# First attention of a two-layer kernel: values projected for two head groups at once, groups unrolled, a written-out order of steps

## The chip, the cores and the metric

The kernel runs on one core of a Trainium2 chip. The metric is the device time of one execution in microseconds. Before the change it is 834.58 us (median of 3 runs, 834.52 to 836.31).

## What is computed

Two transformer layers over 1024 tokens of width 256. The first layer normalises the input and adds to it a causal attention and a feed-forward block whose weights are looked up in a table of 16 values. The second layer is another attention and a mixture of experts; the change does not touch it.

```python
q = (x @ wq).reshape(b, t, H, HD)          # B, T = 2, 512 in the source; here x is 1 x 1024 x 256
k = (x @ wk).reshape(b, t, HKV, HD)        # H = 16 query heads, HKV = 4 key heads, HD = 128
v = (x @ wv).reshape(b, t, HKV, HD)
k = jnp.repeat(k, N_REP, axis=2)           # 4 query heads share one key head and one value head
v = jnp.repeat(v, N_REP, axis=2)
...
scores = scale * jnp.einsum('bhqd,bhkd->bhqk', q, kc)
scores = jnp.where(mask[None, None], -jnp.inf, scores)
...
out = _chunked_attention(q, k, v)          # softmax over the keys, times the values
return out @ wo

w = lut[idx]                               # the feed-forward weights, 3 matrices of 688 x 256
x = x + _L0_attn_ref(xn, ...) + _L0_ffn_ref(xn, ...)
```

## The kernel before, in words

Every fp32 product of the first layer is made of three products of fp32r parts: a tensor `a` is kept as `ah` (ScalarE copies it out of PSUM with rounding) and `al` (VectorE subtracts `ah` from the PSUM value), and TensorE adds `ah.bh + ah.bl + al.bh` (`mm3`, all matmuls carry the helper's line L1196). So each product costs three matmuls, one ScalarE copy and one VectorE subtraction for each bank of 512 columns.

The first attention runs over four groups `g`, each with one key head, one value head and four query heads. The first three are iterations of a hardware loop (`Fori`) on TensorE, ScalarE and VectorE; the fourth is written behind it. In a group every engine walks the same list of steps `STEPS`, made by `attention_steps()`, and does what a step asks of it, each engine in its own order:

- `S u h`: scores of query tile `u` (128 queries, `(u+1)*128` keys) for as many heads as fit in two PSUM banks (4, 4, 2, 2, 1, 1, 1, 1 heads for u = 0 to 7, 22 score steps in a group). Each head takes three matmuls for each chunk of up to 512 keys, and one of `maskb` against `identb` that adds the causal mask on the last 128 keys. 640 keys are chunks of 512 and 128.
- `M`: VectorE's minimum over the keys (L940). `E`: ScalarE's exponential into `prob` (L701), one for each head, with its sum.
- `T u j`: TensorE turns the four heads' 128 x 128 block j of the probabilities into one of two PSUM banks (L1314, 4 instructions); ScalarE copies it to `pth` (L715), VectorE makes `ptl` (L953). There are 36 such blocks, and 8 entries `T u u+1` that turn the reciprocal of the sums. A bank is free again when `ptl` is made, so at most two blocks are on their way.
- `V u j`: three matmuls of 512 columns of the turned block against `vh`, `vl`. After the last one VectorE scales the result into `on` (L962), and GpSimd splits that into `oh` and `ol` (L578, L580).
- `O u`: 12 matmuls of 256 columns with the output weights; VectorE adds them to `acc` (L966).
- `P c`: the ten chunks of the next group's keys and queries (6 matmuls of 512 columns each; `kh`, `kl`, `qh`, `ql`), in slots 23 to 29 of 30. `N 0`, `N 1`: this group's values, each 24 matmuls of 128 columns, in slot 2.
- `L n`: one of 32 look-ups in a group on VectorE, a compare (`hit`, L890) and a multiply-add into `w0` (L899).

In the last group `P` steps with even numbers are `W` steps instead: ScalarE and VectorE split finished feed-forward weights into `w0h`, `w0l`. The feed-forward block behind the fourth group cannot begin before four of the six pieces are split.

GpSimd also splits the weights of the next group's projections in one piece of 1536 columns (`split_qkv`: `wq_h` L561, `wq_l` L563) ahead of unit 5's `oh`. `S 0` of a group waits until all ten chunks have their lower part, and the first `T` waits until both value chunks passed VectorE, because VectorE's queue has them ahead of the reciprocal.

Of the kernel before, what the change touches and what calls it, by code (L numbers as in the profile page):

```python
# [5 lines left out]
ALU = mybir.AluOpType  # L7
# [6 lines left out]
AX_X = mybir.AxisListType.X  # L14

P = 128
# [11 lines left out]
QKV = (HG + 2) * HD0  # L28
# [51 lines left out]
PROJECT_AT = (23, 24, 24, 25, 26, 26, 27, 28, 28, 29)  # L80
VALUES_AT = 2

LOOK_UPS = "001111111111111111111111222220"
O_AFTER = 2


def attention_steps():

    turned, weighed, last = ([[] for _ in range(SLOTS)] for _ in range(3))
    for u in range(TT):  # L100
        entries = [*range(u), u + 1, u]
        for n, j in enumerate(entries):
            q = SCORE_NO[(u, HG - heads_at_once(u))] + 2 + n // 2
            turned[q].append(("T", u, j))
            if j <= u:
                weighed[q + 1].append(("V", u, j))
        last[min(q + 1 + O_AFTER, SLOTS - 1)].append(("O", u))
    slots = []
    entry = 0
    for n in range(SLOTS):  # L110
        slot = []
        for k in range(max(len(turned[n]), len(weighed[n]))):
            slot += turned[n][k:k + 1] + weighed[n][k:k + 1]
        look_ups = [("L", entry + k) for k in range(int(LOOK_UPS[n]))]
        entry += len(look_ups)
        scored = SCORES[n - 1:n] if n else []
        slot = ([("M", *s) for s in scored] + slot[:1] + [("E", *s) for s in scored] + slot[1:2] + look_ups
                + slot[2:] + (last[n] if n < SLOTS - 1 else []) + [("P", c) for c, s in enumerate(PROJECT_AT) if s == n]
                + (last[n] if n == SLOTS - 1 else []) + [("S", *s) for s in SCORES[n:n + 1]])
        if n == VALUES_AT:  # L120
            slot = slot[:1] + [("E", *scored[0]), ("N", 0), ("N", 1)] + [s for s in slot[1:] if s[0] != "E"]
        slots.append(slot)
    assert entry == 2 * LUT
    return [step for slot in slots for step in slot]


STEPS = attention_steps()
ENTRY_NO = {(s[1], s[2]): n for n, s in enumerate([s for s in STEPS if s[0] == "T"])}
BLOCK_NO = {(s[1], s[2]): n for n, s in enumerate([s for s in STEPS if s[0] == "V"])}
ENTRY_AT = {n: key for key, n in ENTRY_NO.items()}  # L130
FIRST_ENTRY = [ENTRY_AT[min(n for n, key in ENTRY_AT.items() if key[0] == u)] for u in range(TT)]

# [5 lines left out]
def two_layers(nc, x, wqkv0, wo0, lut, idx0, w1, router, shared, wg1, wu1, wd1, pick, out):  # L138
    ctx = ExitStack()
    with ctx:  # L140
# [25 lines left out]
        acc = keep.tile("acc", [P, TT, D], F32)  # L166
        xn = keep.tile("xn", [P, TT, D], F32)
        xh = keep.tile("xh", [P, KT, T], F32R)
# [29 lines left out]
        vh = ra.tile("vh", [P, TT, P], F32R)  # L198
        vl = ra.tile("vl", [P, TT, P], F32R)
        qh = ra.tile("qh", [P, HG, T], F32R)  # L200
        ql = ra.tile("ql", [P, HG, T], F32R)
        wq_st = ra.tile("wq_st", [P, KT, QKV], F32)
        wq_h = ra.tile("wq_h", [P, KT, QKV], F32R)
        wq_l = ra.tile("wq_l", [P, KT, QKV], F32R)
# [88 lines left out]
        s_x, s_wq, s_wo = sem("s_x"), sem("s_wq"), sem("s_wo")  # L293
        s_const, s_wsplit, s_wosplit = sem("s_const"), sem("s_wsplit"), sem("s_wosplit")
# [36 lines left out]
        PJ = 12  # L331
        PQK = PJ - HALVES
        CHUNKS = [("k", 0), ("k", 1)] + [("q", h, c) for c in range(2) for h in range(HG)] + [("v", 0), ("v", 1)]

        def steps(more):


            kept = [st for st in STEPS if more or st[0] != "P" or st[1] in (0, 2, 4, 6)]
            return [("W", st[1] // 2) if st[0] == "P" and not more else st for st in kept]

        def projection_bank(c):
            return c % 4 if c < PQK else (O_BANK, Y_BANK)[c - PQK]

# [103 lines left out]
        def unit_scores(i, h):  # L447

            s = 2 * (SCORE_NO[(i, h)] % 2)
            n = heads_at_once(i)  # L450
            return ps[:, s:s + 2, :].rearrange("p b n -> p (b n)")[:, 0:n * score_stride(i)].rearrange(
                "p (h k) -> p h k", h=n)[:, :, 0:causal_width(i)]
# [29 lines left out]
        def _(sp):  # L482
            for t in range(TT):
                sp.dma_start(acc[:, t, :], x[t * P:(t + 1) * P, :]).then_inc(s_x, 16)
            sp.dma_start(wq_st[:], wqkv0[0]).then_inc(s_wq, 16)
# [3 lines left out]
            for g in range(1, G):  # L489

                sp.wait_ge(s_wsplit, 2 * g)
                sp.dma_start(wq_st[:], wqkv0[g]).then_inc(s_wq, 16)
# [48 lines left out]
        def _(pool):  # L541
# [15 lines left out]
            def split_qkv(g):  # L557
                pool.wait_ge(s_wq, 16 * g + 16)
                if g > 0:
                    pool.wait_ge(pj, PJ * g)  # L560
                pool.tensor_copy(wq_h[:], wq_st[:]).then_inc(s_wsplit, 1)  # L561
                pool.wait_ge(s_wsplit, 2 * g + 1)
# [1097 lines left out]
```

## Time and profile before

| | |
|---|---|
| median of 3 runs | 834.58 us |
| the profiled execution | 842.95 us, of which 841.1 us span |
| granted clock of TensorE, mean | 0.967 |
| four groups of the first attention | 41.4 to 504.8 us of the span |
| TensorE busy | 743.5 us, 88% |
| VectorE busy | 606.3 us, 72% |
| ScalarE, GpSimd busy | 401.7 us, 156.6 us |

Busy time of TensorE is the time in which a matmul is under way. Matmuls overlap, so the time that one costs in a dense stretch is read from start to start, and not from its length. Engine names in the rows: PE is TensorE, PEld its weight loads, DVE VectorE, ACT ScalarE, POOL GpSimd. `<-` after an idle time names what ended it.

### The profile page before, as it was taken

The page shows a single profiled execution, that of the slowest core. Times are in us where ns is not written, and L with a number is a line of the kernel's source. Part 1 is how long each engine was busy: PE and PEld are TensorE (multiplying, and loading weights), DVE is VectorE, ACT ScalarE, POOL GpSimd, SP SyncE. Part 2 cuts the span into 40 slices and gives each one's busy share as a digit, 9 for nine tenths or more (in the row PEclk, how much of TensorE's full clock was granted, in tenths as well). Part 3 has the DMA queues.
Part 4 walks back from the last instruction along what each step waited for, and adds up shares of the span by engine and source line. Part 5 has one row for each costly group of instructions (what it writes and reads, how often), then busy time and mean ns, then how long its engine had stood idle before and what let it go on. Part 6 is the DMA issues. An engine that isn't in the chain of part 4 may idle for free.

```text
span 841.1 us, 12833 instructions
## 1 busy us (share of the span) xinstructions
PE 743.5 (88%) x4560; PEld 536.8 (64%) x4564; DVE 606.3 (72%) x1104; ACT 401.7 (48%) x820; POOL 156.6 (19%) x114
## 2 busy tenths in 40 slices
PE   1889999989899799899899968996988889999997
PEld 1678777878678678677787756885753444343334
DVE  6458898678988598987688893557456778686703
ACT  1445554454454464553545632253543345656684
POOL 6012411222310231312131112607110000000000
PEclk9999999999999999999999987997997999999999
DMA  6000010000100100000000004300994000000001
GB/s 203 0 30 2 1 39 1 26 28 0 38 0 0 42 12 0 0 0 0 1 1 1 1 1 110 91 1 1 194 184 74 1 2 1 2 1 3 1 2 51
DMA packets 10725, 24.12 MB, mean 29 GB/s; under 512 B 1784, under 2 KB 3832, under 8 KB 10544
## 3 DMA queue, kind: packets, MB, share of 16 engines
q1 hardware_dynamic: 10208, 21.09, 10.2%
q0 software_dynamic: 464, 2.38, 1.5%
q8 instruction: 26, 0.43, 0.2%
q14 instruction: 27, 0.22, 0.1%
HBM read 21.56 MB, written 4.19 MB: 31 GB/s over the span
## 4 chain that ended last, share of the span: by engine, by line
PE 61%; DVE 21%; issue 9%; ACT 8%; DMA 1%; SPq 1%; DVEq 0%; ACTq 0%
PE ps L1196 53%; PE ps L1314 6%; DVE low L1073 4%; DVE ptl L953 3%; DVE w L899 3%; DVE nmin L940 3%; ACT pt L822 2%; DVE hit L890 2%; ACT pth L715 2%; ACT prob L701 1%; DVE on L962 1%; DVE ql L919 1%; PE ps L1211 1%; DVE w0l L926 1%; ACT xact L800 1%
## 5 line engine op out<-in xcount | busy, mean ns | idle before, releaser
L701 ACT ACTIVATE prob<-ps,nmin 128x128 f32<-128x128 f32 (+7 forms) x128 | 94.3, 741 | 90.4 <-DVE nmin L940 89.5
L953 DVE TENSOR_TENSOR ptl<-ps,pth 128x512 fp32r<-128x512 f32 x144 | 98.2, 682 | 31.7 <-ACT pth L715 30.5
L715 ACT ACTIVATE pth<-ps 128x512 fp32r<-128x512 f32 x144 | 84.8, 596 | 66.8 <-PE ps L1314 66.8
L899 DVE SCALAR_TENSOR_TENSOR w<-hit,lut_sb,w 128x576 bf16 (+1 forms) x128 | 115.0, 898 | 1.2 <-DVE hit L890 0.5
L1073 DVE TENSOR_REDUCE low<-ps 128x1 f32<-128x512 f32 (+3 forms) x192 | 95.0, 550 | 26.2 <-PE ps L1196 25.9
L822 ACT ACTIVATE pt<-ps 128x512 f32<-128x512 f32 (+3 forms) x192 | 85.6, 494 | 54.0 <-PE ps L1196 53.0
L578 POOL CAST oh<-on 128x512 fp32r<-128x512 f32 x32 | 36.9, 1152 | 378.6 <-DVE on L962 378.6
L940 DVE TENSOR_REDUCE nmin<-ps 128x1 f32<-128x640 f32 (+6 forms) x88 | 90.0, 1023 | 19.0 <-PE ps L1196 19.0
L1314 PE MATMUL ps<-ident,prob 128*128 128x128 f32 x576 | 89.4, 281 | 14.6 <-DVE ptl L953 13.0
L1314 PEld LDWEIGHTS ps<-ident,prob 128*128 128x128 f32 x576 | 66.2, 143 | 33.0 <-DVE ptl L953 22.2
L1196 PE MATMUL ps<-pth,vh 128*128 128x512 f32 x144 | 69.3, 481 | 5.9 <-DVE ptl L953 5.8
L1196 PE MATMUL ps<-ks,qs 96*128 96x512 bf16 (+3 forms) x192 | 59.8, 340 | 6.5 <-DVE low L1073 5.4
L1196 PE MATMUL ps<-kh,qh 128*128 128x512 f32 (+3 forms) x192 | 61.6, 375 | 3.5 <-DVE ql L919 3.5
L1196 PE MATMUL ps<-qs,ks 99*128 99x512 bf16 (+3 forms) x192 | 59.2, 333 | 3.8 <-DMA qs<-rows 1.5
L1196 PE MATMUL ps<-maskb,identb 128*128 128x128 bf16 x256 | 58.6, 232 | 0.0
L1196 PE MATMUL ps<-pth,vl 128*128 128x512 f32 x144 | 57.5, 399 | 0.0
L1196 PE MATMUL ps<-ptl,vh 128*128 128x512 f32 x144 | 57.1, 396 | 0.0
L1196 PE MATMUL ps<-kl,qh 128*128 128x512 f32 (+3 forms) x192 | 57.0, 351 | 0.0
L1196 PE MATMUL ps<-kh,ql 128*128 128x512 f32 (+3 forms) x192 | 56.8, 350 | 0.0
L890 DVE TENSOR_SCALAR hit<-idxb 128x576 bf16<-128x576 bf16 x128 | 50.8, 397 | 0.1
L1196 PEld LDWEIGHTS ps<-qs,ks 99*128 99x128 bf16 x192 | 18.1, 98 | 46.9 <-ACT pt L822 32.9
L580 POOL TENSOR_TENSOR ol<-on,oh 128x512 fp32r<-128x512 f32 x32 | 41.6, 1299 | 2.6
(221 smaller groups left out, 1627.9 us busy)
## 6 DMA issues: line engine op xcount, KB each, us to landing
wq_st<-wqkv SPq DMA_DIRECT2D x4, 768.0 KB, 4.3
qs<-scratch SPq DMA_DIRECT2D x24, 128.0 KB, 10.7
ks<-scratch SPq DMA_DIRECT2D x24, 128.0 KB, 12.7
idx_st<-idx SPq DMA_DIRECT2D x4, 576.0 KB, 3.7
wo_st<-wo SPq DMA_DIRECT2D x4, 512.0 KB, 3.3
acc<-x SPq DMA_DIRECT2D x8, 128.0 KB, 2.4
w_st<-w SPq DMA_DIRECT2D x1, 1024.0 KB, 10.6
out<-acc SPq DMA_DIRECT2D x4, 256.0 KB, 2.2
```

Source lines behind the costliest of these rows:

```text
L578: pool.tensor_copy(oh[:, u % 2, :], on[:]).then_inc(osplit, 1)
L580: pool.tensor_tensor(ol[:, u % 2, :], on[:], f32(oh[:, u % 2, :]), ALU.subtract).then_inc(osplit, 1)
L701: ins = act.activation(prob[:, i % 2, h, 0:causal_width(i)], unit_scores(i, h0)[:, k, :], ACT.Exp, scale=-1.0, bias=nmin[:, i % 2, h:h + 1 ...
L715: act.activation(pth[:, b % PT_RING, :], src, ACT.Copy).then_inc(tr_h, 1)
L822: act.activation(pt1[:, n % PT1_RING, 0:q1 - q0], ps[:, n % AHEAD, 0:q1 - q0], ACT.Exp, scale=-1.0).then_inc(b_e, 1)
L890: dve.tensor_scalar(hit[:, n % 2, :], idxb[:, cols], float(n // 2), None, ALU.is_equal).then_inc(s_piece, 1)
L899: dve.scalar_tensor_tensor(out=piece, in0=hit[:, half, :], scalar=lut_sb[:, j:j + 1], in1=piece, op0=ALU.mult, op1=ALU.add).then_inc(s_pie ...
L940: dve.tensor_reduce(nmin[:, i % 2, h:h + n], unit_scores(i, h), AX_X, ALU.min).then_inc(nm, 1)
L953: dve.tensor_tensor(ptl[:, b % PT_RING, :], ps[:, T_BANK + m % 2, :], f32(pth[:, b % PT_RING, :]), ALU.subtract).then_inc(tr_l, 1)
L1073: dve.tensor_reduce(dst, ps[:, bank:bank + -(-width // BANK), :].rearrange("p b n -> p (b n)")[:, 0:width], AX_X, ALU.min).then_inc(a_min, 1)
L1196: return pe.matmul(out_, l, r, start=first, stop=last, skip_group_check=True, **kw)
L1314: ins = pe.transpose(o, src, ident[:])
```

## The change

1. Values. `wv` leaves the group's weights and comes for two groups at once (`wv_st`, 256 columns for each half of the model width). Groups 0 and 2 project the values of their pair in four `N` steps of 12 matmuls with 256 columns; groups 1 and 3 have no `N` step. `vh`, `vl` hold two groups; `vl` lies where `xn` was.
2. The loop over groups is written out; semaphore counts are constants.
3. `attention_steps()` no longer makes the order: two texts do, `EVEN` for groups 0 and 2 and `ODD` for 1 and 3. In both all engines still walk one list. The next tile's scores stand ahead of turns of the tile before, look-ups are spread otherwise, and the reciprocal is a step `R` of its own.
4. Scores of 640 keys are two halves of 320 in two banks; VectorE's minimum and ScalarE's exponential read both.
5. For tiles 0 and 1 the heads in one bank share one mask matmul (512 and 256 columns wide) where each had its own.
6. GpSimd splits the query and key weights in five pieces of 256 columns (2 x 128), one behind each of the units 1 to 5; TensorE waits for each piece. Waits are narrower: `S` of a group's first tile waits for chunk 8 and the third score step for chunk 9; `P 0` no longer waits for all exponentials of the group.

```diff
-PROJECT_AT = (23, 24, 24, 25, 26, 26, 27, 28, 28, 29)
-LOOK_UPS = "001111111111111111111111222220"
...
+EVEN = """
+M00 L S00
+E00 L R0 S10
+M10 N0 E10 E20 M20 M22 S20
+T01 T00 N1 R1 S22
+S30
+T10 E22 V00 N2 R2 T12 V10 T11 T20 M30 N3 M32 S32
...
+V72 V73 T75 T76 O6 L L L L P5 T78 T77 V74 V75 L P6 V76 V77 L P7 P8 P9 O7 L
+"""
+ODD = """
+E00 S00
+M00 M10 L R0 S10
+S20
+L E10 R1 M20 T01 T00 E20 S22
+M22 T10 E22 V00 L R2 T12 S30
...
+T73 T74 V71 O6 L V72 V73 L L T75 T76 V74 P5 T78 L T77 P6 V75 V76 V77 P7 P8 L P9 O7 L
+"""
...
+        def score_chunks(i):
+            w = causal_width(i)
+            return [(0, w // 2), (w // 2, w // 2)] if BANK < w < BANK + 2 * P else key_chunks(i)
...
-            def group(g, last):
-                split_wo(g)
-                for u in range(TT):
-                    if u == 5 and not last:
-                        split_qkv(g + 1)
-                    unit_split(g, u)
+            def group(g):
+                split_wo(g)
+                for u in range(TT):
+                    unit_split(g, u)
+                    if g < G - 1 and 1 <= u <= QK_PIECES:
+                        split_qk(g + 1, u - 1)
+                    if g < G - 1 and g % PAIR == 1 and u == 0:
+                        split_wv(g // PAIR + 1)
...
                 if chunk[0] == "v":
-                    first = True
-                    for a in range(4):
-                        tok = slice((chunk[1] * 4 + a) * P, (chunk[1] * 4 + a + 1) * P)
-                        o = bank[:, a * P:(a + 1) * P]
-                        w = slice((HG + 1) * P, (HG + 2) * P)
+                    pe.wait_ge(s_wvsplit, 2 * (g // PAIR) + 2)
+                    pe.wait_ge(*y_free(("N", chunk[1]), g))
+                    for a in range(2):
+                        t = 2 * chunk[1] + a
+                        tok = slice(t * P, (t + 1) * P)
+                        o = bank[:, a * PAIR * P:(a + 1) * PAIR * P]
                         for kt in range(KT):
...
+                    if k % bank_heads == bank_heads - 1:
+                        _, m = score_chunks(i)[-1]
+                        bank = s + k // bank_heads + len(score_chunks(i)) - 1
+                        o = ps[:, bank, 0:bank_heads * score_stride(i)] if bank_heads > 1 else ps[:, bank, 0:m]
+                        o = o.rearrange("p (h k) -> p h k", h=bank_heads)[:, :, m - P:m]
+                        masks = maskb[:].rearrange("p (h k) -> p h k", h=1).broadcast_to([P, bank_heads, P])
+                        ins = mm(o, identb[:], masks, False, True)
...
-            with pe.Fori(0, G - 1) as g:
-                group(g, True)
-            group(G - 1, False)
+            for g in range(G):
+                group(g)
```

## Rows read from the trace of the kernel before

**Rows 1.** Windows by group: length; busy (count) of PE, PEld, DVE, ACT, POOL; clock; DMA.

```profile
41.40:160.00 118.60, 109.96 (x664) 90.33 (x664) 97.96 (x160) 58.55 (x122) 25.02 (x19) 0.99 0.04 13
160.00:278.30 118.30, 110.02 (x665) 90.26 (x665) 98.69 (x160) 57.97 (x121) 27.68 (x21) 0.99 0.05 16
278.30:396.00 117.70, 108.55 (x664) 89.01 (x664) 98.22 (x160) 56.58 (x120) 27.84 (x21) 1.00 0.03 10
396.00:504.80 108.80, 96.53 (x592) 78.75 (x592) 90.06 (x150) 53.79 (x114) 19.81 (x16) 0.96 0.00 1
```

**Rows 2.** The page's chain that ended last, share of the span by engine.

```profile
PE 61%; DVE 21%; issue 9%; ACT 8%; DMA 1%; SPq 1%; DVEq 0%; ACTq 0%
```

**Rows 3.** Timeline, TensorE in full flow, second group: start, length, what.

```profile
186.98 0.60 PE L1314 MATMUL ps<-ident,prob 128*128 128x128 f32 x4
...
188.12 0.45 PE L1196 MATMUL ps<-kh,qh 128*128 128x512 f32 x2
188.41 0.51 PE L1196 MATMUL ps<-kl,qh 128*128 128x512 f32 x2
188.75 0.50 PE L1196 MATMUL ps<-kh,ql 128*128 128x512 f32 x2
189.09 0.23 PE L1196 MATMUL ps<-maskb,identb 128*128 128x128 bf16 x1
189.16 0.61 PE L1314 MATMUL ps<-ident,prob 128*128 128x128 f32 x4
...
198.24 0.28 PE L1196 MATMUL ps<-wo_h,oh 128*128 128x256 f32 x1
...
199.68 0.46 PE L1196 MATMUL ps<-kh,qh 128*128 128x512 f32 x2
```

**Rows 4.** Who waited for whom in the second group: TensorE (total us, times, longest).

```profile
PE ps L1314 <- DVE ptl L953: 3.6, 7, 1.2
PE ps L1314 <- DVE rsum L949: 2.3, 2, 1.5
```

**Rows 5.** The same view for VectorE, second group.

```profile
DVE ptl L953 <- ACT pth L715: 7.3, 10, 2.0
DVE nmin L940 <- PE ps L1196: 4.5, 5, 2.1
DVE vl L914 <- ACT vh L673: 4.1, 2, 2.5
```

**Rows 6.** Timeline of the values' projection, second group, and the first turn behind it.

```profile
163.59 0.31 PE L1196 MATMUL ps<-wq_h,xh 128*128 128x128 f32 x1
...
168.88 0.27 PE L1196 MATMUL ps<-wq_h,xl 128*128 128x128 f32 x1
...
170.42 0.17 DVE L949 RECIPROCAL rsum<-ssum 128x4 f32<-128x4 f32 x1
...
170.65 0.65 PE L1314 MATMUL ps<-ident,rsum 128*128 128x128 f32 x4 [1.50 <-DVE rsum L949]
```

**Rows 7.** Windows just behind that projection; the granted clock is third from the end.

```profile
170.60:174.00 3.40, 3.35 (x16) 2.74 (x17) 1.38 (x3) 1.19 (x2) 0.00 (x0) 0.62 0.00 0
174.00:176.00 2.00, 1.70 (x9) 1.23 (x8) 1.84 (x4) 0.60 (x1) 0.00 (x0) 0.80 0.52 168
```

**Rows 8.** Timeline, GpSimd and VectorE while the next weights are split, second group.

```profile
221.00 3.53 DVE L899 SCALAR_TENSOR_TENSOR w<-hit,lut_sb,w 128x576 bf16 x1
...
226.28 0.80 DVE L899 SCALAR_TENSOR_TENSOR w<-hit,lut_sb,w 128x576 bf16 x1
...
220.43 3.49 POOL L563 TENSOR_TENSOR wq_l<-wq_st,wq_h 128x1536 fp32r<-128x1536 f32 x1
```

**Rows 9.** Timeline, the start of the third group's scores.

```profile
278.29 0.33 PE L1196 MATMUL ps<-kh,qh 128*128 128x128 f32 x1 [0.71 <-DVE ql L919]
```

**Rows 10.** Timeline, the first group's scores behind the ten projections.

```profile
41.46 0.33 PE L1196 MATMUL ps<-kh,qh 128*128 128x128 f32 x1 [1.41 <-DVE ql L919]
```

**Rows 11.** Timeline, TensorE at the end of the fourth group.

```profile
504.84 0.80 PE L1196 MATMUL ps<-xh,w0h 128*128 128x512 f32 x1 [1.67 <-DVE w0l L926]
```

More of the change, by code:

```diff
@@ new lines @@
+E30 T21 V11 E32 T23 O0 T22 M40 M41 S40
+S41
+T30 E40 V20 L V21 V22 R3 L T31 T32 E41 M42 M43 O1 E42 L L M50 E43 S42
+S43
+T34 T33 L V30 S50
+V31 V32 R4 T40 M51 S51
+V33 L T41 T42 O2 V40 E50 L E51 T43 S52
+M52 S53
+M53 V41 T45 T44 O3 V42 V43 E52 E53 L L T50 M60 S60
+V44 L T51 T52 E60 S61
+M61 R5 V50 T53 E61 V51 V52 S62
+L L L M62 M63 T54 L L S63
+E62 E63 T56 O4 V53 M70 T55 S70
+V54 T60 E70 S71
+M71 V55 T61 E71 L T62 S72
+M72 T63 V60 V61 L O5 T64 R6 L T65 M73 V62 S73
+V63 V64 V65 E72 L T67 L L T66 E73 P0 P1 T70 L V66 P2 R7 T71 T72 P3 P4 T73 V70 V71 T74 L
@@ new lines @@
+V72 V73 T75 T76 O6 L L L L P5 T78 T77 V74 V75 L P6 V76 V77 L P7 P8 P9 O7 L
[6 more added lines that the diff above has]
+M22 T10 E22 V00 L R2 T12 S30
+V10 M30 T11 E30 M32 S32
+T20 T21 V11 E32 R3 S40
+T23 M40 T22 M41 O0 T30 S41
+V20 V21 T31 V22 E40 E41 L T32 O1 S42
+S43
+V30 V31 M42 E42 L M43 L T34 T33 S50
+L V32 E43 M50 T40 T41 V33 S51
+E50 E51 M51 L R4 T42 S52
+M52 T43 L O2 V40 E52 M53 V41 S53
+L T45 V42 T44 S60
+V43 L E53 T50 M60 T51 S61
+V44 M61 T52 R5 O3 V50 V51 E60 S62
@@ L671, in projected @@
                 elif chunk[0] == "v":
[L672 to L673 removed]
+                    tiles = slice(2 * chunk[1], 2 * chunk[1] + 2)
+                    ins = act.activation(vh[:, tiles, :], src.rearrange("p (a b) -> p a b", a=2), ACT.Copy)
                 else:
@@ L681, in large_weights, with group @@
                 act.activation(w0h[:, cols], w0[:, cols], ACT.Copy).then_inc(w0_h, 1)
-            def group(g, more):
-                for st in steps(more):
+            def group(g):
+                for st in group_steps(g):
                     if st[0] == "P":
@@ L926, in small_weights, with group @@
                 dve.tensor_tensor(w0l[:, cols], w0[:, cols], f32(w0h[:, cols]), ALU.subtract).then_inc(w0_l, 1)
-            def group(g, more):
-                for st in steps(more):
+            def group(g):
+                for st in group_steps(g):
                     if st[0] == "P":
@@ L970, in _ @@
             dve.wait_ge(s_lut, 16)
-            for c in range(PQK):
+            for c in range(PROJECTIONS):
                 projected(0, c)
-            with dve.Fori(0, G - 1) as g:
-                group(g, True)
-            group(G - 1, False)
+            for g in range(G):
+                group(g)
             for n in range(4, 6):
@@ L1337, in _ @@
-            group(G - 1, False)
+            for g in range(G):
+                group(g)
             def w0_tile(which, kt, it):
```

369 lines of the change are left out of this document (197 added, 172 removed).

## The prediction

> **What bounds the kernel now.** I read three views. First the windows by group [rows 1]: the three looped groups last 118.6, 118.3 and 117.7 us, the fourth 108.8 us, together 463.4 us of 841.1. The change touches nothing behind them. In each TensorE is busy about 110 us and VectorE 98 us, so no engine alone explains the length; the reader is to see two nearly full queues that wait for one another. Then the chain [rows 2]: 61% TensorE, 21% VectorE. Third, TensorE's timeline in a dense stretch, for what its work costs from start to start.
>
> Those prices [rows 3]: a turn with its three matmuls of 512 columns takes 1.14 us (186.98 to 188.12). An output projection, 12 matmuls of 256 columns, takes 1.44 us, so 0.12 each. Against that the values [rows 6]: 48 matmuls of 128 columns from 163.59 to 168.99, 0.113 each. Half the columns cost the same. A turn is then four times 0.11, and 512 columns cost (1.14 - 0.44)/3 = 0.233. The pair 512 + 128 of a head with 640 keys costs 0.34 (188.41 to 188.75), and a mask 0.07 (189.09 to 189.16).
>
> A looped group's work on TensorE by these: 36 pairs of turn and weighing 41.0; 8 turned reciprocals 3.5; 8 output projections 11.5; ten projection chunks, 60 x 0.233 = 14.0; values 5.4; scores, for each head three times (0.11 + 0.12 + 0.18 + 0.23 + 0.34 + 0.35 + 0.41 + 0.47) over the eight widths, 6.6, times four 26.5, with 32 masks 28.7. Sum 104.1. So 14.1 us of 118.2 are gaps. The fourth group has no chunks (14.0) and its last output projection comes later (1.4): 88.7 of work and 20.1 of gaps; there VectorE with 90.1 is the fuller.
>
> Where the 14.1 are: TensorE waits 3.6 us for `ptl` and 2.3 us for the reciprocal in front of turns [rows 4]. One is 1.50 us long, behind the values: both chunks must pass VectorE before the reciprocal [rows 6]. Behind it the granted clock is 0.62 for 3.4 us and 0.80 for 2 us, so partly at 1.2 GHz, which loses 3.4 x 0.38 + 2 x 0.20 = 1.7 us [rows 7]. Later GpSimd subtracts 1536 columns in 3.49 us, and a look-up on VectorE beside it takes 3.53 instead of 0.80, with the `ptl` that TensorE wants behind it [rows 8]; cost 2.7. At the end, the next group's scores wait 0.71 for the last `ql` [rows 9]. The rest, some 7 us, is small waits for `ptl` and the refill behind them.
>
> **The change, part by part.** *Values.* Two groups cost 2 x 5.4 = 10.8 now and 48 x 0.12 = 5.8 then. Even groups gain 0.4 of work, odd ones and the fourth lose 5.4. VectorE and ScalarE handle four banks per pair as before, all in the even group: 1.4 us more there, 1.4 less in the others.
>
> *640 keys.* 320 columns lie between 256 (0.12) and 512 (0.233): 0.15 by a line, so 0.30 for 0.34, times 12: -0.5 a group, between 0 and -1.2. *Masks.* Eight of 0.07 in tiles 0 and 1 become one of at most 0.233 and two of 0.12: -0.1, between -0.3 and +0.1. Both together -0.6.
>
> Work after: even 104.1 + 0.4 - 0.6 = 103.9; odd 98.1; fourth 98.1 - 15.4 = 82.7.
>
> *Order, even groups.* TensorE's queue has S00 S10 N0 S20 T01 T00 N1 S22 S30. The values now fill the time in which VectorE and ScalarE turn the first scores into probabilities, and VectorE meets `N0` only after the second minimum. I leave 0.5 us of gaps there and no fall of the clock. End: the last chunks and O7 keep their places, but S00 waits for chunk 8 alone, with chunk 9 and O7 (1.4 + 1.4 us) between: 0.3 left of about 1.2. In the middle look-ups are moved from crowded places; nothing in the rows prices that. Its ends are no gain and all of the small waits; with 7 us there I take 3.7 as left, a little over half, because VectorE stays 93% full of a group of that length. *The split of weights:* five pieces of 256 columns. The subtraction scales from 3.49 us to 0.6 each. Total GpSimd time stays, the longest hold falls to 0.6, and each look-up met loses less. Ends 0 and 3.5 us for a group (five subtractions and as many smaller copies, each meeting a look-up); I take 1.0 against 2.7. VectorE's `ptl` queue is what lies behind such a look-up, and TensorE's turn behind that. Gaps 0.5 + 0.3 + 3.7 + 1.0 = 5.5: even group 109.4.
>
> *Order, odd groups.* No values stand between S10 and S20. S20 needs the banks of S00, so minimum and four exponentials pass on VectorE and ScalarE with only S10 as cover, and R0 stands behind a look-up. So the first turn waits about as it does now: between 0 and the 1.50 and 1.7 of rows 6 and 7; I take 2.7, nearer the upper end as the cover is missing. With 0.3, 1.0 and 4.0: 8.0, odd group 106.1.
>
> *Fourth group.* VectorE bounds it: 90.1 - 1.4 = 88.7 busy. Its idle time is 18.7 now; a looped group shows its parts, 7.3 for `pth`, 4.5 for scores, 4.1 for the values' copies [rows 5]. The 4.1 go; of the rest I keep 10: 98.7. What follows starts on the split weights that VectorE makes behind its look-ups [rows 11], so this engine's end counts there and not TensorE's.
>
> Sum: 109.4 + 106.1 + 109.4 + 98.7 = 423.6 against 463.4, -39.8. In front of the first group S00 waits 1.41 us for chunk 9's `ql` [rows 10]; it now waits for chunk 8 only, one chunk of 1.4 earlier: -1.4 (between 0 and -1.4). Together -41.2. The profiled execution takes 842.95 (841.1 span and 1.85 around it), so about 801.8; it lies 8.4 above the median of the runs, and I take the same difference from that: 834.58 - 41.2 = 793.4.
>
> *Loop written out.* The fourth group, which is straight code, shows the same kinds of waits as the looped ones, and the boundary between groups waits for `ql` only [rows 9]. I cost it at nothing; end in the other direction +-0.7, that wait. The weights' and indices' transfers keep their order on SP and stand a group ahead; nothing on TensorE waits for them, and a group would have to shrink by more than half first.
>
> The Trainium skill ("Runtime: NRT & Kernel Launch", section "Instruction fetch mechanics") says that a taken branch out of the fetched window forces a fetch before execution goes on. By it each of the turns of the loop would give something back; the trace shows 0.71 at the turn, and another cause for it. A rule that speaks against the change is in the Trainium skill's page "SBUF — State Buffer", section "Who interferes with whom": GpSimd and VectorE hold a shared port pair for a whole instruction, and the loser blocks fully. The 3.53 us look-up agrees; by the rule ten short operations block up to ten times where two blocked twice, which is the upper end of 3.5 above and would take 3 x 2.5 = 7.5 us off the gain.
>
> **The rivals.** *A, the order brings nothing.* Gaps stay at 14.1; only work goes. Even 118.0, odd 112.2; the fourth loses the 4.1 and 1.4 of the values on VectorE: 103.3. Sum 451.5, so 834.58 - 11.9 - 1.4 = 821.3. For it: both queues are already 93% and 83% full [rows 1]. Against: 3 us of each group are plainly due to where the values stand.
>
> *B, the order closes nearly all.* 2 us of gaps over the fuller engine: 105.9, 100.1, 105.9, 90.7, sum 402.6: 834.58 - 60.8 - 1.4 = 772.4. Against: at most two blocks are on their way at a time, and the two queues are nearly equally long.
>
> *C, slower: minima that block VectorE.* Its queue is in order; a minimum that stands ahead of its scores stops look-ups and `ptl` behind it. Now 4.5 us for 22 minima [rows 5]. VectorE has some 96 us of work in a group (98.7 less the 2.7); it reaches 118 with 22 us idle, of which 7.3 are waits for `pth`, so from 0.65 us per minimum on it is no gain. At 0.9, a score step that is only then running, 123 a group and 116 in the fourth: 485, +21.6, so 856. For it: in both texts two minima often follow one another directly (M40 M41, M42 M43), the second a whole score step early. Against: then TensorE runs ahead, and its waits are cover.
>
> *D, the wide value matmuls don't cost half.* If 256 columns took 0.23 here, even groups gain 5.4: 793.4 + 10.8 = 804. Against it the 0.12 of the output projection.
>
> **How the numbers follow.** Forecast 793.4, its own range 780 to 812, chance 0.60; D, within it, 0.07; A, 812 to 828, 0.17; B, 765 to 780, 0.08; C 0.06; the remainder of 0.02 no change. The range 776 to 818 holds forecast and D, half of A and a third of B, 0.79. A measurement here tells 0.2%, 1.7 us, from no change. Faster 0.90 (a little of A taken off), within 0.2% 0.03, slower 0.07.
>
> **What would show it.** Right: two group lengths, near 109 and 106, and about 99 for the fourth; no idle time of 1.5 us behind values and a granted clock of 1.00 at an even group's start; no look-up over 1.5 us; 96 value matmuls 0.12 apart. Wrong: a clock below 1 at the start of odd groups for longer than 5 us; more than 8 us of VectorE waiting for scores (C); more TensorE time in waits for `ptl` than now (A).

## The result and the profile after

The changed kernel takes 786.56 us (median of 4 runs, 782.54 to 789.55) against 835.44 us before; the ratio is 0.941 with a 95% interval of 0.9365 to 0.9456. That is 48.9 us less, where 41.2 were forecast. The profiled execution took 786.01 us with a span of 784.0 us. Beside the 842.95 us of the profiled execution before, that is 56.9 us less. The profiled execution before lies 7.5 us above the median of 835.44, so the two traces differ by more than the medians do, and traces are compared group by group below.

The page's first line, busy time by engine, and then the windows by group, which answer to [rows 1]:

```profile
PE 710.6 (91%) x4448; PEld 518.1 (66%) x4448; DVE 596.0 (76%) x1104; ACT 393.3 (50%) x818; POOL 158.1 (20%) x150
```

```profile
37.80:145.10 107.30, 106.05 (x660) 89.20 (x660) 94.41 (x160) 57.87 (x124) 24.56 (x26) 1.00 0.04 13
145.10:246.90 101.80, 99.71 (x613) 83.76 (x613) 93.42 (x158) 54.65 (x118) 29.02 (x30) 1.00 0.06 18
246.90:355.90 109.00, 106.20 (x662) 89.26 (x661) 97.28 (x162) 55.99 (x122) 28.39 (x28) 1.00 0.03 11
355.90:450.70 94.80, 85.61 (x541) 70.79 (x539) 88.80 (x149) 51.54 (x112) 18.16 (x16) 1.00 0.00 1
```

Columns as there: window, its length, busy time of TensorE, its weight loads, VectorE, ScalarE and GpSimd with counts, granted clock, DMA. The four groups take 107.3, 101.8, 109.0 and 94.8 us, 412.9 together where the kernel before took 463.4. So 50.5 of the trace's 57.1 us of span lie in them. Another 3.6 lie ahead: scores begin at 37.85 us for 41.46 [rows 10]. The last 3.0 lie behind the groups, in the first layer's feed-forward block and the second layer, whose code is the same; the granted clock there is 0.97 for 0.94 before.

TensorE's waits in the second group now, and VectorE's: total us, times, longest (compare [rows 4] and [rows 5]):

```profile
PE ps L1395 <- DVE rsum L1038: 1.2, 1, 1.2
PE ps L1285 <- ACT prob L794: 0.9, 1, 0.9
```

```profile
DVE ql L1011 <- ACT qh L767: 3.7, 6, 1.3
DVE nmin L1032 <- PE ps L1285: 2.4, 3, 1.3
DVE ptl L1043 <- ACT pth L808: 1.7, 5, 0.4
```

The many waits of TensorE for `ptl` are gone in this group; what is left is at the group's start. TensorE is idle for 2.1 us of the group (101.8 less 99.7 busy) and was for 8.3 before. VectorE waits 1.7 us for `pth` where it waited 7.3; in the first and third group it waits 5.0. The values' matmuls have 256 columns and stand 0.12 us apart, from start to start (TensorE's timeline, first group; compare [rows 6], 0.113 for 128 columns):

```profile
41.38 0.28 PE L1285 MATMUL ps<-wv_h,xl 128*128 128x256 f32 x1
41.50 0.28 PE L1285 MATMUL ps<-wv_h,xh 128*128 128x256 f32 x1
41.62 0.28 PE L1285 MATMUL ps<-wv_l,xh 128*128 128x256 f32 x1
```

The start of an odd group has two gaps on TensorE, 0.88 us in front of the scores of tile 2 and 1.21 us in front of the first turn:

```profile
149.40 0.41 PE L1285 MATMUL ps<-kh,qh 128*128 128x384 f32 x1 [0.88 <-ACT prob L794]
...
152.10 0.62 PE L1395 MATMUL ps<-ident,rsum 128*128 128x128 f32 x4 [1.21 <-DVE rsum L1038]
```

and in the two windows from there the granted clock is 1.00, where [rows 7] had 0.62 and 0.80:

```profile
149.40:152.00 2.60, 1.49 (x8) 1.04 (x8) 2.53 (x7) 1.93 (x8) 0.00 (x0) 1.00 0.62 200
152.00:156.00 4.00, 3.90 (x28) 3.42 (x29) 3.77 (x7) 3.18 (x9) 0.00 (x0) 1.00 0.46 149
```

The fourth group still ends on VectorE. TensorE's timeline there shows, in brackets, the idle time and its releaser:

```profile
430.52 1.09 PE L1395 MATMUL ps<-ident,prob 128*128 128x128 f32 x8 [1.37 <-DVE ptl L1043]
...
434.01 0.50 PE L1285 MATMUL ps<-pth,vh 128*128 128x512 f32 x1 [1.70 <-DVE ptl L1043]
...
447.06 0.65 PE L1395 MATMUL ps<-ident,rsum 128*128 128x128 f32 x4 [2.10 <-DVE ptl L1043]
```

### The profile page after: what moved, and what is told of

Its sections match the earlier page's. It is cut to its first block and busy times, and to the rows that moved or that the text cites. A ratio compares the mean times of both kernels' runs of the same rounds, so it can differ in the third digit from the quotient of the medians.

```text
span 784.0 us, 11911 instructions
## 1 busy us (share of the span) xinstructions
PE 710.6 (91%) x4448; PEld 518.1 (66%) x4448; DVE 596.0 (76%) x1104; ACT 393.3 (50%) x818; POOL 158.1 (20%) x150
## 5 line engine op out<-in xcount | busy, mean ns | idle before, releaser
L991 DVE SCALAR_TENSOR_TENSOR w<-hit,lut_sb,w 128x576 f32<-128x576 bf16 x128 | 109.2, 853 | 1.4
L1043 DVE TENSOR_TENSOR ptl<-ps,pth 128x512 fp32r<-128x512 f32 x144 | 95.7, 683 | 14.9 <-ACT pth L808 14.8
L665 POOL CAST oh<-on 128x512 fp32r<-128x512 f32 x32 | 27.8, 869 | 319.0 <-DVE on L1052 319.0
L1395 PE MATMUL ps<-ident,prob 128*128 128x128 f32 x576 | 81.7, 274 | 2.4 <-DVE ptl L1043 2.3
L1285 PE MATMUL ps<-pth,vh 128*128 128x512 f32 x144 | 64.2, 446 | 3.9 <-DVE ptl L1043 2.4
L1285 PE MATMUL ps<-kh,qh 128*128 128x512 f32 (+4 forms) x192 | 62.1, 377 | 1.8 <-ACT prob L794 1.8
L1285 PE MATMUL ps<-kh,ql 128*128 128x512 f32 (+4 forms) x192 | 55.3, 342 | 0.0
L1285 PE MATMUL ps<-kl,qh 128*128 128x512 f32 (+4 forms) x192 | 55.1, 341 | 0.0
L1285 PE MATMUL ps<-maskb,identb 128*128 128x128 bf16 (+2 forms) x236 | 53.1, 229 | 0.0
L982 DVE TENSOR_SCALAR hit<-idxb 128x576 bf16<-128x576 bf16 x128 | 45.2, 353 | 0.1
## 6 DMA issues: line engine op xcount, KB each, us to landing
w_st<-w SPq DMA_DIRECT2D x1, 1024.0 KB, 10.9
```

The source lines that it names most:

```text
L665: pool.tensor_copy(oh[:, u % 2, :], on[:]).then_inc(osplit, 1)
L982: dve.tensor_scalar(hit[:, n % 2, :], idxb[:, cols], float(n // 2), None, ALU.is_equal).then_inc(s_piece, 1)
L991: dve.scalar_tensor_tensor(out=piece, in0=hit[:, half, :], scalar=lut_sb[:, j:j + 1], in1=piece, op0=ALU.mult, op1=ALU.add).then_inc(s_pie ...
L1043: dve.tensor_tensor(ptl[:, b % PT_RING, :], ps[:, T_BANK + ENTRY_NO[key] % 2, :], f32(pth[:, b % PT_RING, :]), ALU.subtract).then_inc(tr_l, 1)
L1285: return pe.matmul(out_, l, r, start=first, stop=last, skip_group_check=True, **kw)
L1395: ins = pe.transpose(o, src, ident[:])
```

## The experiments

Group lengths are from the first score matmul of a group to that of the next, and to the first feed-forward matmul for the fourth. "Start" is the first score matmul, "rest" what follows the groups in the profiled span. Each ratio is to the kernel before as measured beside that run (medians of 835.44 to 839.01 us), so rows are best compared by their ratios.

| kernel | start | groups | sum | rest | median us | ratio to before |
|---|---|---|---|---|---|---|
| before | 41.5 | 118.6, 118.3, 117.7, 108.8 | 463.4 | 336.3 | 835.44 | 1 |
| changed | 37.9 | 107.3, 101.8, 109.0, 94.8 | 412.9 | 333.3 | 786.56 | 0.941 (0.9365 to 0.9456) |
| changed, again | 39.3 | 107.3, 101.8, 108.9, 95.8 | 413.8 | 331.5 | 786.58 | 0.9398 (0.9349 to 0.9447) |
| before, loop written out | 40.4 | 117.8, 117.2, 118.4, 106.9 | 460.3 | 327.8 | 833.49 | 0.9959 (0.9926 to 0.9992) |
| changed, old order | 41.0 | 125.5, 112.5, 122.7, 103.9 | 464.6 | 329.7 | 843.63 | 1.0066 (1.0027 to 1.0104) |
| old order, values spread | 37.4 | 121.3, 112.2, 120.5, 104.3 | 458.4 | 328.6 | 826.73 | 0.9886 (0.9822 to 0.995) |
| EVEN order everywhere | 40.5 | 107.3, 109.6, 108.9, 105.7 | 431.6 | 331.8 | 806.15 | 0.9638 (0.9598 to 0.9677) |
| that, values by group | 38.8 | 107.3, 108.6, 108.6, 106.2 | 430.6 | 332.9 | 803.54 | 0.9611 (0.9567 to 0.9656) |
| weights in one piece | 38.8 | 111.3, 104.8, 111.4, 94.8 | 422.2 | 337.0 | 798.13 | 0.9527 (0.9469 to 0.9585) |
| 640 as 512 + 128 | 38.4 | 107.9, 102.2, 109.5, 96.4 | 416.0 | 331.0 | 788.84 | 0.9388 (0.9322 to 0.9455) |
| own masks | 37.4 | 107.7, 103.5, 109.3, 95.2 | 415.6 | 337.5 | 792.97 | 0.9442 (0.9386 to 0.9499) |
| first splits later | 32.2 | 107.6, 103.3, 110.9, 94.8 | 416.6 | 336.9 | 787.6 | 0.9395 (0.9349 to 0.9441) |
| reciprocal first | 38.3 | 107.8, 100.9, 107.7, 94.0 | 410.5 | 336.7 | 783.52 | 0.9342 (0.9298 to 0.9385) |
| together | 33.0 | 107.8, 101.4, 107.7, 95.4 | 412.2 | 330.1 | 777.75 | 0.9277 (0.924 to 0.9315) |

The rest differs from 327.8 to 337.5 us between traces although its code is the same in all. It goes with the clock: the granted clock in it is 0.98 where it lasts 327.8 us, 0.97 at 331.5 and 333.3 us, and 0.94 or 0.95 at 336.3 to 337.5 us. Whole executions show the same: of the six of "changed, again", four have a mean granted clock of 0.985 to 0.991 and take 784.0 to 786.7 us, two have 0.974 and take 792.1 and 792.9. So a difference of a few microseconds is read from the groups and not from the span. Groups are named first to fourth here; the recorded expectations also count them from 0.

### The loop alone

```diff
-            with pe.Fori(0, G - 1) as g:
-                group(g, True)
+            for g in range(G - 1):
+                group(g, True)
             group(G - 1, False)
```

The same edit is made on ScalarE and VectorE.

> The kernel before with the loop over the first three groups written out and nothing else. Theory 1 (the prediction's): the loop costs nothing that shows, group lengths 118 us as before, time 835 within 2 us. Rival: each turn of the loop costs some 2 us that the chain of waits hides, groups 116 to 117 us, time near 829; that would explain most of what the change gained beyond the forecast.

Measured 833.49 us against 836.31 beside it, ratio 0.9959 with an interval just below 1 (0.7 to 6.2 us less), and groups of 117.8, 117.2 and 118.4 us. The loop costs less than the rival said and a little more than nothing. Where the gain lies is not shown: the four groups are 3.1 us shorter in the trace, of which 1.9 in the fourth, which never was in the loop, and the third is 0.7 longer. This is no part of the large gain. The Trainium skill ("Runtime: NRT & Kernel Launch", section "Instruction fetch mechanics") says that a taken branch whose target is not in the fetched window waits for a fetch. If the three turns do so here, the interval leaves room for about 2 us each at most.

### The old order in the changed kernel

```diff
-STEPS = [attention_steps(EVEN), attention_steps(ODD)]
+STEPS = [attention_steps(True), attention_steps(False)]
...
+        if n == VALUES_AT and even:
+            slot = head + [("N", k) for k in range(4)] + [s for s in slot if s not in head]
```

`attention_steps` is the old generator again, with `R` ahead of each tile's first `T`.

> The changed kernel (values in pairs, five pieces, halves of 320, shared masks, narrow waits, no loop) with the steps in the order that the kernel before generated; the four value steps stand together in slot 2 of even groups, none in odd ones. Theory 1 (the order carries about two thirds of the gain): even groups 115 to 118 us, odd ones 109 to 112, the fourth about 103, time 805 to 820. Rival (work, waits and pieces carry it, the order little): even groups near 109, odd near 104, time below 795.

Measured 843.63 us, ratio 1.0066: slower than before the change by an interval that leaves out 1, and 57 us above the changed kernel. The time lies outside both expectations. The second group (112.5) and the fourth (103.9) are within 1 us of what was expected, the first and the third are 125.5 and 122.7. The profiled execution (837.36 us) lies 6.3 us below the median, so the groups show too little of the loss. Windows at the start of the first group (columns as above):

```profile
46.00:50.00 4.00, 0.90 (x7) 0.93 (x8) 0.69 (x1) 2.23 (x9) 0.00 (x0) 1.00 0.00 0
50.00:55.00 5.00, 3.49 (x17) 3.23 (x16) 0.69 (x1) 0.60 (x1) 0.00 (x0) 0.50 0.00 0
55.00:60.00 5.00, 3.49 (x16) 3.04 (x14) 0.69 (x1) 0.60 (x1) 0.00 (x0) 0.50 0.00 0
```

TensorE is at its lower clock, 1.2 GHz, for 10 us (0.50), after it had been busy for 0.90 of 4 us. What it waited for in that group:

```profile
PE ps L1258 <- DVE vl L979: 6.2, 3, 3.2
PE ps L1368 <- DVE rsum L1011: 3.7, 2, 2.2
```

The four value chunks go through one PSUM bank. In a row each waits until ScalarE and VectorE have emptied it (`vl`, 3 times, 6.2 us), and at half the clock the chunks themselves are slow (0.21 us from matmul to matmul, for 0.12). The next run takes that apart; its edit is shown against this one.

```diff
-        if n == VALUES_AT and even:
+        if VALUES_AT <= n < VALUES_AT + 4 and even:
...
-            slot = head + [("N", k) for k in range(4)] + [s for s in slot if s not in head]
+            slot = head + [("N", n - VALUES_AT)] + [s for s in slot if s not in head]
```

> The changed kernel in the order of the kernel before, as in the run with the old order, but the four value steps one to a slot (2 to 5) and not in a row. Theory 1 (four value chunks through one PSUM bank, one behind another, each wait for ScalarE and VectorE, and that made even groups of 125.5 and 122.7 us): even groups fall to 116 to 119 us, the odd stay near 112, time 820 to 828. Rival (the old order as such is bad for the new division of values): even groups stay above 121 us.

Measured 826.73 us, even groups 121.3 and 120.5. Neither expectation holds in full: 4.2 and 2.2 us of the two even groups go with the row of four, and they stay above 120 us. In the first group the granted clock is 0.97 for 0.95, which by its length is about 3 of the 4.2. Two waits for the reciprocal, which stands on VectorE behind a value chunk, remain at the first group's start:

```profile
45.45 0.65 PE L1368 MATMUL ps<-ident,rsum 128*128 128x128 f32 x4 [3.15 <-DVE rsum L1011]
...
53.91 0.62 PE L1368 MATMUL ps<-ident,rsum 128*128 128x128 f32 x4 [1.92 <-DVE rsum L1011]
```

With this run the split of the gain can be read within one set of runs of before (837.44 us): everything but the order is worth 10.7 us (837.44 to 826.73), the order 40.2 (826.73 to the 786.58 of the changed kernel). Part of the 40 is clock: in the four groups the granted clock is 0.97, 0.98, 0.97 and 0.97 here and 1.00, 1.00, 1.00 and 0.98 in the second trace of the changed kernel. The missing shares, each times the length of its group, come to some 12 us against 2 (an estimate). The old order is also no neutral base, as its even groups are longer than before the change (121.3 for 118.6). Against the loop written out, the same new work in the old order takes 458.4 us in the groups where the old work took 460.3. Which feature of the new order carries how much, scores ahead or look-ups spread, was not tried one by one.

### One text for all groups, and the values' work

```diff
-STEPS = [attention_steps(EVEN), attention_steps(ODD)]
+STEPS = [attention_steps(EVEN), [st for st in attention_steps(EVEN) if st[0] != "N"]]
```

> The changed kernel with the EVEN order in all groups, the value steps left out of it in odd ones. Theory 1 (the gain comes from scores standing ahead and spread look-ups, which both texts have): odd groups 102 to 104 us for 101.8, the fourth 95 to 97 for 94.8, time at most 5 us above the changed kernel's. Rival (each text is fitted to its group and that matters): odd groups above 105, time over 8 us above.

Measured 806.15 us: the rival. The second group takes 109.6 us for 101.8, longer than an even group that has 48 matmuls more, and the fourth 105.7 for 94.8. Windows of the second group, 4 to 17 us behind its start:

```profile
152.00:156.00 4.00, 2.14 (x11) 1.75 (x12) 3.89 (x8) 0.00 (x0) 0.01 (x1) 0.86 0.68 260
156.00:160.00 4.00, 2.96 (x12) 2.25 (x11) 1.18 (x2) 3.65 (x14) 0.00 (x0) 0.50 0.05 18
160.00:165.00 5.00, 4.62 (x23) 3.15 (x22) 2.49 (x5) 1.87 (x5) 0.00 (x0) 0.83 0.00 0
```

TensorE is busy 2.14 of 4 us and then at half the clock. TensorE's own steps up to there hardly differ between the two texts; VectorE's do. EVEN has two look-ups ahead of the second minimum (M00 L L R0 M10), behind which the values' matmuls used to run, and ODD has the minimum first (M00 M10 L R0). In the fourth group the granted clock is 0.92 over 105.7 us (0.52 from 373 to 380 us, 0.54 from 451 to 462), for 1.00 in the changed kernel: some 8 us of clock where the group is 10.9 us longer. How far the clock is the cause there, and not a sign of the longer waits, was not taken apart.

The next kernel projects values for each group alone, with that order in all groups:

```diff
-                        o = bank[:, a * PAIR * P:(a + 1) * PAIR * P]
+                        of = slice(g % PAIR * P, (g % PAIR + 1) * P)
+                        o = bank[:, (a * PAIR + g % PAIR) * P:(a * PAIR + g % PAIR + 1) * P]
...
-                            ins = mm3(o, xh[:, kt, tok], xl[:, kt, tok], wv_h[:, kt, :], wv_l[:, kt, :],
+                            ins = mm3(o, xh[:, kt, tok], xl[:, kt, tok], wv_h[:, kt, of], wv_l[:, kt, of],
```

> As the run with the EVEN order in all groups, but each group projects its own values alone: four steps of 12 matmuls with 128 columns in every group. It differs from that run by 48 matmuls of 0.113 us in each odd group (5.4 us) and by narrower copies. Theory 1 (TensorE bounds the looped groups, so its work counts in full): odd group 1 longer by 5 us, the fourth by 1 to 3, as VectorE bounds it; together +6 to +8 us, even groups 0.4 shorter. Rival (the value matmuls filled gaps anyway): below +3 us.

Measured 803.54 us, with intervals that overlap those of the run above, and 430.6 us in the groups for 431.6. The 5.4 us of value matmuls in an odd group cost nothing in this order: they stand where TensorE otherwise waits, and they keep it busy. The granted clock of the second group is 1.00 here and 0.97 in the run above, and 0.03 of 109.6 us is 3.3 us. The expectation of +6 to +8 fell. So taking work off TensorE paid only where the order filled the place that it left.

### The pieces on GpSimd

```diff
+                    if g < G - 1 and u == 5:
+                        split_qk(g + 1, 0)
                     unit_split(g, u)
-                    if g < G - 1 and 1 <= u <= QK_PIECES:
-                        split_qk(g + 1, u - 1)
...
-            for piece in range(QK_PIECES):
-                split_qk(0, piece)
+            split_qk(0, 0)
```

`split_qk` now takes all 2 x 640 columns at once.

> The changed kernel with the query and key weights split in one piece of 2 x 640 columns ahead of unit 5, as before the change, and in one piece at the start. Theory 1 (a long GpSimd subtraction holds VectorE): one look-up of some 2.9 us in each of three groups, groups 0 to 2 longer by 1 to 2 us each, and the first projection starts 2 us later because the layer normalisation on VectorE waits; together +5 to +8 us. Rival (the rule of one block per short operation, so pieces cost as much): groups equal or shorter within 0.5 us, start alone +2.

Measured 798.13 us, 11.6 above the changed kernel; by the ratios (0.9527 for 0.941) it is 9.8. The three groups with a split are longer by 4.0, 3.0 and 2.4 us, the fourth, which has none, by nothing. VectorE's look-up and GpSimd's subtraction in the first group:

```profile
95.32 3.26 DVE L986 SCALAR_TENSOR_TENSOR w<-hit,lut_sb,w 128x576 f32<-128x576 bf16 x1
...
95.03 2.94 POOL L638 TENSOR_TENSOR wq_l<-wq_st,wq_h 128x1280 fp32r<-128x1280 f32 x1
```

and what TensorE then waits for in front of a turn, in that group (total, times, longest):

```profile
PE ps L1390 <- DVE ptl L1038: 2.9, 2, 2.7
```

The look-up is held until the long subtraction ends, and the `ptl` behind it comes 2.7 us late. Just behind that wait the granted clock is 0.72 for 6 us (102 to 108 us), 1.7 us of the first group's 4.0. The price is higher than the 1.7 us a group that I had taken. At the start of the kernel nothing was lost: scores begin at 38.8.

### Halves of 320, masks

```diff
-            return [(0, w // 2), (w // 2, w // 2)] if BANK < w < BANK + 2 * P else key_chunks(i)
+            return key_chunks(i)
```

> The changed kernel with scores of 640 keys as chunks of 512 and 128 again. Theory 1: 12 matmul pairs of 0.34 for 0.30 us in each group, groups 0 to 2 longer by 0.3 to 0.6 us, +2 us in all at most. Rival (two halves change also which bank is free first, for minimum and exponential): outside 0 to +3 us.

The first three groups are longer by 0.6, 0.4 and 0.5 us: theory 1, with the work that 0.34 against 0.30 us gives. The fourth is 1.6 us longer than in one trace of the changed kernel and 0.6 than in the other, in which its clock was 0.98 too.

```diff
-                    if k % bank_heads == bank_heads - 1:
-                        ...
-                        masks = maskb[:].rearrange("p (h k) -> p h k", h=1).broadcast_to([P, bank_heads, P])
-                        ins = mm(o, identb[:], masks, False, True)
+                    at = k % bank_heads * score_stride(i) + m - P
+                    ins = mm(ps[:, bank, at:at + P], identb[:], maskb[:], False, True)
```

> The changed kernel with one mask matmul for each head again (32 for 27 in a group). Theory 1: within 0.3 us a group, 1 us in all, either sign. Rival (what stands in front of the first minimum counts at every group's start): +0.3 to +0.5 a group.

Groups are longer by 0.4, 1.7, 0.3 and 0.4 us: the rival for three of them, small as it is. In the second, the granted clock is 0.58 in the stretch from 7 to 11 us behind its start, where the changed kernel had 1.00. The median of 792.97 us is no price of the masks: three of its four executions have a mean granted clock of 0.974 (792.4 to 793.8 us), and the one with 0.987 took 786.2.

### Three edits that try to go further

```diff
             for piece in range(QK_PIECES):
+                if piece == 1:
+                    pool.wait_ge(s_xn, TT)
                 split_qk(0, piece)
```

> The changed kernel, but at the start GpSimd splits only the key weights before the normalised input is made, and waits for that input ahead of the four query pieces, the values' and the output weights. Theory 1 (GpSimd's operations and VectorE's with two SBUF inputs or in a fast mode shut each other out): the eight instructions that make xn take 2.7 us instead of 5.6, the first projection starts near 18.3 us of the span instead of 21.2, and the time falls by 2 to 3 us, as a piece (1.1 us) is ready before each pair of chunks (1.4 us each) needs it. Rival (the xn instructions are slow for another reason, or the pieces come too late for the projections): no change or up to 2 us slower.

The scores begin at 32.2 us, 5.6 earlier than in the changed kernel, and the time is the same (787.6 us). The trace shows 3.7 us lost again in the groups and 3.6 in the rest. Two of its windows, near the start of the second and the third group:

```profile
147.00:151.00 4.00, 4.00 (x21) 3.53 (x21) 2.60 (x6) 2.32 (x6) 0.00 (x0) 0.62 0.43 134
...
253.00:257.00 4.00, 4.00 (x21) 3.58 (x21) 0.24 (x2) 3.20 (x11) 0.00 (x0) 0.65 0.02 4
```

The steps are those of the changed kernel and so are the gaps in front of them (0.88 and 1.22 us in the second group, 1.51 and 0.65 in the third); there the clock stayed at 1.00, here it is 0.62 and 0.65 for 4 us each, 1.4 to 1.5 us of loss each. In the rest it is 0.95 for 0.97. The six executions say the same: five have a mean granted clock of 0.967 to 0.974 and take 787.3 to 791.6 us, where two of the changed kernel at 0.974 took 792.1 and 792.9; the sixth has 0.987 and takes 781.2, where the changed kernel at 0.985 to 0.991 took 784.0 to 786.7. At a like clock the earlier start is thus worth some 3 to 5 us, and it is lost because more of the executions ran with a lower clock. That rests on few executions, and the intervals of the two kernels are 4 us wide to either side.

```diff
-M00 L S00
-E00 L R0 S10
-M10 N0 E10 E20 M20 M22 S20
+M00 S00
+E00 S10
+M10 R0 N0 E10 L E20 M20 L M22 S20
...
-M00 M10 L R0 S10
+M00 M10 R0 L S10
 S20
-L E10 R1 M20 T01 T00 E20 S22
+E10 R1 M20 T01 T00 L E20 S22
```

> The changed kernel with the first look-ups of a group put behind the second minimum and the reciprocal on VectorE (M00 M10 R0 and then L), in both texts. Theory 1 (the first turn waits for a reciprocal that stands behind look-ups): the idle time before it falls from 1.2 and 1.5 us to under 0.5, groups 1 to 3 shorter by 1 to 2 us each, granted clock 1.00 there, time 3 to 5 us lower. Rival (the look-ups only move the wait to the scores of tile 2 or to the first ptl): groups within 0.5 us.

The idle time in front of the first turn is gone in all groups; 0.82, 0.88 and 0.88 in front of the scores of tile 2 stay in the first, second and fourth. The second group's start:

```profile
150.33 0.41 PE L1285 MATMUL ps<-kh,qh 128*128 128x384 f32 x1 [0.88 <-ACT prob L794]
...
151.65 0.60 PE L1395 MATMUL ps<-ident,rsum 128*128 128x128 f32 x4
```

The second to fourth group are 0.9, 1.2 and 1.8 us shorter than in the changed kernel on the same chip, the first 0.5 longer. Most of the 1.8 is the clock, 1.00 for 0.98 over 95.7 us. The median is 3.1 us lower, but the two intervals overlap: theory 1 by the traces of the second and third group, not settled by the times.

The last kernel has both edits and splits the output weights in four pieces:

```diff
-                pool.tensor_copy(wo_h[:], wo_st[:]).then_inc(s_wosplit, 1)
-                pool.wait_ge(s_wosplit, 2 * g + 1)
-                pool.tensor_tensor(wo_l[:], wo_st[:], f32(wo_h[:]), ALU.subtract).then_inc(s_wosplit, 1)
+                for h in range(HG):
+                    pool.tensor_copy(wo_h[:, h, :], wo_st[:, h, :]).then_inc(s_wosplit, 1)
+                    pool.wait_ge(s_wosplit, 2 * (g * HG + h) + 1)
+                    pool.tensor_tensor(wo_l[:, h, :], wo_st[:, h, :], f32(wo_h[:, h, :]), ALU.subtract).then_inc(s_wosplit, 1)
```

> The run above, with the output weights split in four pieces of 256 columns on GpSimd in place of one of 1024, and with the first query pieces held back until the normalised input is made. Theory 1: the cast of the indices at a group's start takes 0.75 us and not 2.35, groups 1 to 3 another 0.5 to 1.5 us shorter, scores start 3 to 5 us earlier in the span; time 775 to 781, faster than both kernels. Rival (what is won at the start or in a group is lost again in stretches at the lower clock behind it): 784 to 788.

Measured 777.75 us (776.63 to 779.15), ratio 0.9277 (0.924 to 0.9315); the changed kernel on the same chip has 0.9398 (0.9349 to 0.9447). So this one is faster than the changed kernel, by some 9 us. It is faster than the run with the reciprocal alone too: the two intervals overlap by a little, but all six executions here (776.6 to 779.2) lie below all six there (781.1 to 787.5). The start carries 6.4 of the 9 us (33.0 for 39.3). All six have a mean granted clock of 0.985 to 0.989, so here the earlier start is not lost again; why the clock holds in this kernel and not with the start alone is not shown. The eight instructions that make `xn` on VectorE (start, length), in the changed kernel's second trace, where GpSimd splits query, value and output weights beside them:

```profile
12.95 7.88 DVE L957 TENSOR_SCALAR xn<-acc,mv,ln 128x256 f32<-128x256 f32 x8
```

and in this kernel:

```profile
12.78 2.67 DVE L960 TENSOR_SCALAR xn<-acc,mv,ln 128x256 f32<-128x256 f32 x8
```

The part on the output weights is not shown: the cast of the indices took 2.35 us beside GpSimd's 2.79 in the changed kernel's third group,

```profile
248.35 2.79 POOL L658 TENSOR_TENSOR wo_l<-wo_st,wo_h 128x1024 fp32r<-128x1024 f32 x1
...
249.40 2.35 DVE L987 CAST idxb<-idx_st 128x1152 bf16<-128x1152 int32 x1
```

but with the reciprocal alone the cast takes 0.75 us there already, and the groups of this run are no shorter than in that one (412.2 for 410.5; the fourth has a clock of 0.98 here). The gaps at the second group's start are 0.74 and 0.18 us now:

```profile
144.88 0.41 PE L1288 MATMUL ps<-kh,qh 128*128 128x384 f32 x1 [0.74 <-ACT prob L797]
...
147.42 0.44 PE L1288 MATMUL ps<-kh,qh 128*128 128x384 f32 x1 [0.18 <-ACT prob L797]
```

## Why the prediction was right, and where it was off

Step by step, as the prediction put them:

*The bound.* Right: two nearly full queues that wait for one another. The fourth group is VectorE's; towards its end TensorE waits 1.37, 1.70 and 2.10 us for `ptl`. One part of it went another way: the feed-forward block was to wait for split weights as in [rows 11], and in the changed kernel its first matmul stands directly behind the last weighing.

*The prices.* The value matmuls of 256 columns at 0.12 us hold, so rival D is out. Halves of 320 are worth 0.4 to 0.6 us a group for a forecast of 0.5. The masks are worth 0.3 to 0.4 for 0.1. Two small sums of the prediction are off: rival C's limit is 14.7 us over 22 minima, 0.67 and not 0.65, and the chances in the range add up to 0.78 and not 0.79.

*Even groups.* 109.4 forecast, 107.3 and 109.0 measured, with a full clock behind the first scores. TensorE is idle for 1.3 us of the first group. The difference between the two is at their start: in the third group TensorE waits 1.51 us for the reciprocal, which stands behind two look-ups and a cast of 2.35 us. So one sign that the prediction named, no idle time of 1.5 us behind the values, failed there.

*Odd groups.* 106.1 forecast, 101.8 measured. The step that was mis-sized is the gaps: 2.7 at the start measured 0.88 + 1.21 with no fall of the clock, and of the 4.0 and 1.0 in the middle no idle time of TensorE is left in the second group's trace. I had taken a little over half of the small waits as left; the written order removed all that show. The 16.5 us by which this group is shorter are 6.2 us less idle time, 6.0 of work by the prices, 1.7 of clock [rows 7], and 2.6 that I cannot assign.

*Fourth group.* 98.7 forecast, 94.8 measured, VectorE idle for 6.0 us (94.8 less 88.8 busy) and not for 10.

*The pieces.* One piece costs 9.4 us over three groups, 1.7 of them clock, where I had 5.1, and the end in which ten short operations cost as much as two long ones is refuted by the run with one piece. The rule of the Trainium skill behind it ("SBUF — State Buffer", section "Who interferes with whom") agrees with the 3.26 us look-up; short holds are met as well, but hardly a `ptl` comes late behind one. The prediction's sign of no look-up over 1.5 us failed: two took 1.87 us. The one in the second group stands beside a subtraction on GpSimd for `ol` (1.29 us), and not beside a piece.

*The start.* -1.4 forecast, -3.6 and -2.1 in the two traces. The step itself came out: from chunk 9's first matmul to the scores it is 1.58 us in the first trace for 2.98 before. The remainder lies ahead of chunk 9. The first projection starts at 21.2 or 23.6 us for 23.8, which hangs on how long GpSimd's work holds the normalisation; I had not seen that it touches it. And in the first one or two chunks some matmuls stand 0.43 us apart, eight before the change, ten and six in the two traces of the changed kernel, where later ones stand 0.23 apart. In the two runs that hold the split back until the input is normalised none does, which is 2.3 and 1.4 us of their earlier start. The record of the clock shows 1.00 in all these stretches, and the cause is open.

*The loop.* Cost at nothing within 0.7 us; it is worth about 3 us, 0.4% (0.1 to 0.7%).

*How the gain divides.* This is the step that was furthest off. Rival A gave the changed kernel 821.3 us if the order brought nothing; the same work in the old order, values spread, takes 826.7, and with the values in a row 843.6, slower than before. The forecast had some 28 us from the order (821.3 less 793.4) and 13 from everything else; the runs show 40 and 11. Rival A's odd groups (112.2) and fourth (103.3) came out to within 1 us (112.2 and 104.3); its even groups, 118.0, measured 121.3 and 120.5. The forecast's mechanism holds and its size, 41.2 for 48.9, was short by what the order did in odd groups, in the fourth and at the holds.

Rival C (minima that block VectorE) is out: VectorE waits 2.4 us for scores in the second group, less than the 4.5 before. Rival B is out too, since the groups stay 10 us above its 402.6.

## What to carry to other kernels

Where two engines are both nearly full, count the work that a change removes, but ask of each piece what fills its place: here some 12 us less work for TensorE shortened the groups by 2 to 5 us in the old order, and a fitted order brought 40 us more. Put the next tile's independent work in front of the first dependent one at a group's start (part of the order here, not tried alone), and a small instruction that another engine waits for (a reciprocal) ahead of large ones that nobody waits for. Cut long GpSimd operations into pieces wherever VectorE works at the same time, and keep them away from a short serial chain on VectorE.

## What was not expected of the hardware

- Eight instructions on VectorE that take 2.67 us undisturbed took 5.62 and 7.88 us in two traces of the changed kernel, while GpSimd split weights beside them. Beside the pieces of 0.4 and 0.73 us single ones took 0.43 to 0.89 us for 0.41. The longest took 1.43 us beside the values' subtraction (1.27 us) and, in the second trace, 2.50 beside the output weights' (2.34 us). So small pieces protect an instruction from a long hold and still slow a row of short ones.
- The same steps with the same gaps gave a granted clock of 1.00 in one trace and of 0.58 to 0.65 for 4 us in others. A gap of 1 to 2 us is therefore worth up to 1.5 us more than its length, or nothing, and which of the two was not predictable from the order. What decides it was not tried.
- A start that was 5.6 us earlier gave no lower median by itself, and together with smaller gaps gave 9 us. That the clock is the cause of the first is seen in two windows (3 us), in the rest (0.95 for 0.97), and in the executions, which are 3 to 5 us faster than those of the changed kernel at a like clock. Why more of them ran at a lower clock is not known.
